# A limit of two on the indirect DMAs that GpSimd has in flight

**Trace summary.** How to read it: one execution, slowest core, us unless ns; L and a number is a source line. 1 busy time by engine, 2 the same in 40 slices (tenths; PEclk the granted TensorE clock), 3 DMA queues, 4 the chain that set the end, 5 groups by cost and what they waited for, 6 DMA issues and landing times. The chain is left out here.

```text
span 1232.9 us, 20385 instructions
## 1 busy us (share of the span) xinstructions
PE 1042.5 (85%) x7308; PEld 967.9 (79%) x7308; DVE 710.1 (58%) x1710; ACT 510.7 (41%) x1074; POOL 353.1 (29%) x537
## 2 busy tenths in 40 slices
PE   0979998369699999996956689999996899998884
PEld 0779998258599999995845579999895899997874
DVE  4557776344278888883366334544442445544786
ACT  2436665132266666662214333333331343333442
POOL 1034455355000000005771000000002255666442
PEclk9999999579889999997986789999997999998998
DMA  5051000012277776752200000000001000000000
GB/s 169 1 211 47 1 2 1 0 65 73 101 232 224 229 246 221 233 184 77 69 2 17 26 1 1 2 1 1 1 1 52 2 1 1 1 1 2 14 27 31
DMA packets 52267, 79.09 MB, mean 64 GB/s; under 512 B 5280, under 2 KB 33568, under 8 KB 52192
## 3 DMA queue, kind: packets, MB, share of 16 engines
q1 hardware_dynamic: 44448, 61.57, 15.6%
q0 software_dynamic: 4912, 14.42, 3.4%
q10 hardware_dynamic: 2832, 2.10, 0.5%
HBM read 59.47 MB, written 18.61 MB: 63 GB/s over the span
## 5 line engine op out<-in xcount | busy, mean ns | idle before, releaser
L76 PE MATMUL bank<-rx_hi,rw_hi 128*128 128x256 f32 x368 | 107.0, 291 | 4.2 <-DVE rw_lo L529 4.2
L78 PE MATMUL bank<-rx_hi,rw_lo 128*128 128x256 f32 x368 | 104.8, 285 | 0.0
L77 PE MATMUL bank<-rx_lo,rw_hi 128*128 128x256 f32 x368 | 104.8, 285 | 0.0
L529 DVE TENSOR_TENSOR rw_lo<-rraw,rw_hi 128x1024 fp32r<-128x1024 f32 x72 | 87.9, 1221 | 11.2 <-ACT rw_hi L489 11.2
L479 POOL DMA_DIRECT2D routed_results<-rys x23 | 16.5, 718 | 240.8 <-DVE rys L552 240.8
L1971 POOL IOTA row_i<- 128x13 int32 x1 | 0.1, 150 | 276.8 <-SPq L765 276.8
L489 ACT ACTIVATE rw_hi<-rraw 128x1024 fp32r<-128x1024 f32 x72 | 75.6, 1050 | 0.5 <-DMA rraw<-w2T 0.4
L76 PEld LDWEIGHTS bank<-rx_hi,rw_hi 128*128 128x128 f32 x368 | 71.3, 194 | 4.6 <-issue 4.6
L956 DVE TENSOR_TENSOR acpt<-bank,acpt 128x512 fp32r<-128x512 f32 x64 | 37.5, 588 | 60.9 <-ACT acpt L891 60.9
L77 PEld LDWEIGHTS bank<-rx_lo,rw_hi 128*128 128x128 f32 x368 | 71.4, 194 | 0.0
L78 PEld LDWEIGHTS bank<-rx_hi,rw_lo 128*128 128x128 f32 x368 | 71.3, 194 | 0.0
(11 more groups left out here) (437 smaller groups left out, 3865.2 us busy)
## 6 DMA issues: line engine op xcount, KB each, us to landing
rraw<-w1T SPq DMA_DIRECT2D x24, 512.0 KB, 5.2
rraw<-w3T SPq DMA_DIRECT2D x24, 512.0 KB, 5.0
rraw<-w2T SPq DMA_DIRECT2D x24, 512.0 KB, 3.9
routed_rows<-zeros SPq DMA_DIRECT2D x12, 512.0 KB, 11.0
rxr<-routed_rows SPq DMA_DIRECT2D x24, 256.0 KB, 4.2
routed_results<-rys POOLq DMA_DIRECT2D x23, 256.0 KB, 4.4
X<-x ACTq DMA_DIRECT2D x4, 512.0 KB, 12.7
out<-X SPq DMA_DIRECT2D x16, 128.0 KB, 1.7
```

The source lines that it names most:

```text
L76: pe.matmul(out, wh, xh, start=first, stop=False)
L77: pe.matmul(out, wh, xl, start=False, stop=False)
L78: return pe.matmul(out, wl, xh, start=False, stop=last)
L529: dve.tensor_tensor(w_lo[:, par, k * DC * F:(k + 1) * DC * F], raw[:, k * DC * F:(k + 1) * DC * F], w_hi[:, par, k * DC * F:(k + 1) * DC * ...
```

**Timings so far.**

| what | before |
|---|---|
| median of 3 runs | 1239.92 us |
| profiled execution | 1234.64 us, span 1232.9 us |
| granted TensorE clock, mean | 0.935 |
| PE, DVE, ACT, POOL busy | 85%, 58%, 41%, 29% |
| 32 scatters start (GpSimd, L1477) | 255.3 to 298.5 us |
| VectorE adds the first shared expert's last block (L350) | from 327.26 us |
| 32 gathers start (L1489) | 563.5 to 604.3 us |
| VectorE adds the second shared expert's last block (L350) | from 634.71 us |
| first statistics of the next stage (L147) | 645.96 us |

**Computes.**

```python
shared = zeros_like(xf)
for i in range(2):                       # two shared experts
    shared = shared + _ffn(xf, sw1[i], sw2[i], sw3[i])
logits = xf @ router_w.T + expert_bias
rw, sel = top_k(logits, 2)
rw = softmax(rw)
onehot = one_hot(sel, 8)
combine = einsum('tk,tke->te', rw, onehot)
# for each expert e: out += combine[:, e] * _ffn(xf, w1[e], w2[e], w3[e])
out = out + shared
...
```

**Change tried.** Two semaphores each take the place of `scattered` and `gathered`. The DMAs count on them in turn, and before each one but the first two, GpSimd waits until all earlier ones of the same semaphore have landed. So at most two are out at a time. The final wait is for both semaphores.

```diff
             (weighed,) = sems(ph, "weighed")
 
+            scattered_by = sems(ph, "scattered_even scattered_odd")
+            gathered_by = sems(ph, "gathered_even gathered_odd")
+
             def scatter(pool):
                 for k in range(2):
                     for i in range(NT):
+                        if k * NT + i >= 2:
+                            pool.wait_ge(scattered_by[i % 2], 16 * ((k * NT + i) // 2))
                         pool.indirect_dma_start(rows_in[:, :], bass.IndirectOffsetOnAxis(ap=pos[:, k, i:i + 1], axis=0),
-                                                XN[:, i * D:(i + 1) * D], None).then_inc(scattered, 16)
-                pool.wait_ge(scattered, 16 * 2 * NT)
+                                                XN[:, i * D:(i + 1) * D], None).then_inc(scattered_by[i % 2], 16)
+                for s in scattered_by:
+                    pool.wait_ge(s, 16 * NT)
...
                 def gather(pool):
                     for i in range(NT):
                         for k in range(2):
+                            if i:
+                                pool.wait_ge(gathered_by[k], 16 * i)
                             pool.indirect_dma_start(back[:, k, i, :], None, rows_out[:, :],
                                                     bass.IndirectOffsetOnAxis(ap=pos[:, k, i:i + 1], axis=0))\
-                                .then_inc(gathered, 16)
-                    pool.wait_ge(gathered, 16 * 2 * NT)
+                                .then_inc(gathered_by[k], 16)
+                    for s in gathered_by:
+                        pool.wait_ge(s, 16 * NT)
```

More of the change, by code:

```diff
@@ L107, in build @@
         free_sems = [nc.alloc_semaphore(f"signal{i}") for i in range(140)]
-        scattered, gathered, stored_results = (nc.alloc_semaphore(n) for n in ("scattered", "gathered", "stored_results"))
+        (stored_results,) = (nc.alloc_semaphore(n) for n in ("stored_results",))
         def sems(ctx, names):
```

**Outcome.** Run time went up by 0.70%.

The changed kernel takes 1246.26 us (median of 10 runs, 1243.13 to 1250.66), beside 1238.33 us for the kernel before (median of 10). The ratio is 1.0070, with a 95% interval from 1.0049 to 1.0091: slower by 6 to 11 us.

The account below looks back on a forecast made before the run. The prediction took gathers, weighings and VectorE's last additions to bound the phase: gathers 8 us later, with slack and slower weighings about 7 us (2.5 if hidden). It took 6 us: 1246 us, range 1239 to 1253.

Parts of the forecast that it names:

- The room of the scatters: Scatters beside the first shared expert: last starts at 298.5 us, VectorE adds the expert's result only from 327.26 us, so they have room.
- Slack at the end: Last weighing ends about 639.23 us, VectorE's second four additions begin near 640.9 us: a slack of 1.7 us.
- The pace of the gathers: Each gather waits for the landing two back: 1.57 us a step in place of 1.31, weighings start 8 us later.
- 0.30 us of idle time: GpSimd's idling between gathers, probably following the wait; if hidden, 1.42 us a step and the phase ends 2.5 us later.
- The weighings: Some fall under VectorE's first four additions, up to 2.86 us in place of 0.93; 4.9 us of additions finish about 1.7.
- The prediction's total of 7 us: Move of the end of the gathers' phase, about 7 us, with nothing later giving it back; 6 us was taken.
- The way to the other side: Waits free, contention falls: gathers land in 2.5 us, cadence stays 1.31 us, time stays 1239.5 us; no separate chance given.

**Why the prediction was right, and which of its terms were mis-sized.**

**The cause.** The change made the kernel 0.70% slower (1.0049 to 1.0091) because a limit of two makes the gathers take 1.61 us a step instead of 1.32, and the gathers begin the chain (gathers, weighings on GpSimd, VectorE's last additions) that the next stage waits for. With the limit on the gathers alone the kernel took 1245.09 us beside 1234.42 us for the kernel before (ratio 1.0094). With three gathers allowed in flight the time was 1236.57 us (ratio 1.0016, interval on both sides of 1), and with one allowed 1289.09 us (one run). The number behind them is the round trip: a gather lands 2.8 us after it starts (2.76 at the median), and GpSimd starts the next 0.26 us after that. Two share 3.0 us, 1.5 us each, while GpSimd on its own issues one every 1.25 us. Three in flight would need only 1.0 us each, which is below what GpSimd can issue, so that limit hardly binds.

**The room of the scatters: right.** The prediction argued that the last scatter starts 29 us before the first shared expert's last additions. In the changed kernel it starts at 303.6 us, 26.7 us before them, and the first gather still comes 308.2 us after the first scatter, as before. With the scatters limited alone, that distance was 308.1 us. The median of that kernel was 4.2 us above the kernel before, at the edge of the measurement (ratio 1.0025, 1.0001 to 1.0049). In its trace 4.6 us of delay stand already at the first scatter, so no cost of the scatters shows; what moves that start is open.

**Slack at the end: right.** The prediction read 1.7 us between the end of the last weighing on GpSimd and the second four additions on VectorE that need it. Its own terms give 1.8 us (636.2 plus four of 1.22 us is 641.1 us). So does the trace: in the changed kernel the first four take 4.83 us, which puts the start of the second four before at about 640.99 us. The changed kernel shows 8.9 us of waiting there instead, and all of the rest of the shift went through.

**The pace of the gathers: mechanism right, term too small.** The prediction forecast 8 us more for the 31 steps; the traces show 49.91 - 40.77 = 9.14 us. It counted a landing of 2.8 us, 0.04 us to wake and 0.30 us of idle time for two steps, 1.57 us each. Two steps measured 3.04 us at the median, 1.52 us each. The idle time does follow the wait, as the prediction thought probable: waking and idling together are 0.26 us where it had 0.34 us. By this the forecast was 0.05 us a step too slow. But it set a steady pace against a mean of before (1.32 us, where the steady pace was 1.25 us), and left out what interrupts the pace: at 1.52 us the 31 steps would be 47.1 us, and 2.8 us more went to interruptions. About 2.0 us of them fall at the latest landing, where GpSimd waited 2.39 us instead of 0.8 us. Another late landing cost 0.4 us, and most of the rest are gathers that took GpSimd 1.2 to 1.9 us instead of 0.94 us, which the kernel before has too.

**The weighings: term left too small.** With the gathers late, GpSimd's weighings run under more of VectorE's additions. The 32 of them took 33.60 us instead of 32.11 us, 1.5 us more. The prediction's total of 7 us leaves about 0.7 us for this (7 - 8 + 1.7). It took the longest weighing of before, 2.86 us, for each one beside the first four additions, and so 1.7 of them; in the trace those beside the additions average 2.08 us, and the 4.8 us touch three of them. These are the weighings that touch the first four additions, in the kernel before (first fence; two are left by then) and after (count, busy us, mean ns):

```profile
L1495 POOL TENSOR_SCALAR back<-back,w 128x256 f32<-128x256 f32 x2 | 3.8, 1890 | 0.0
```

```profile
L1504 POOL TENSOR_SCALAR back<-back,w 128x256 f32<-128x256 f32 x3 | 6.2, 2083 | 0.0
```

A free weighing is 0.92 us. The Trainium skill, in "GPSIMD Engine Reference", section "Key points", says that GpSimd shares its SBUF interfaces with VectorE and contends with VectorE instructions that have two SBUF inputs. The trace agrees: the additions read two such inputs, and the weighings beside them averaged 2.08 us, while 11 weighings just before them averaged 0.99 us.

**The sum.** 9.1 us (gathers) + 0.1 (from the last gather to the first weighing) + 1.5 (weighings) - 1.8 (slack) + 0.1 (wake of VectorE) = 9.0 us, by which the distance from the first gather to the first statistics of the next stage grew. The measured times give 7.9 us by their medians, and the interval is 6 to 11 us. That nothing later gives it back was right within what single traces show: from the first statistics to the end it is 586.9 us before and 589.2 us after.

**The time.** The prediction took 6 us and said 1246 us; 1246.26 us was measured. That is nearer than the terms deserve. It had taken 6 us, between the 7 us of its sum and the 2.5 us that it saw if the 0.30 us of idle time were hidden, without saying why there; the shift was 9.0 us in the trace and 7.9 us between the medians. Its base, the median of 3 runs, was 1239.92 us, and 10 runs put the kernel before at 1238.33 us, so base and shift erred to opposite sides, which is luck. The chances, 0.48 for within 0.5% and 0.47 for slower, fit the 6 us, which are 0.48% of the time. The measured ratio of 1.0070 lies on the slower side of that border, with an interval that just reaches it.

**The way to the other side: it did not happen.** The prediction said that with fewer DMAs out a landing could take 2.5 us, and the pace would stay as it was. Landings stayed at 2.8 us at the median with one, two or three gathers allowed in flight. Even 2.5 us would have kept the pace only with the 0.30 us of idle time hidden: by the prediction's own terms (2.5 + 0.04 + 0.30) / 2 is 1.42 us.

**What to carry to other kernels.**

In these runs a limit of n DMAs in flight paced them at the round trip divided by n, from a DMA's start over its landing to the next start, or at the issuing engine's own interval if that is longer. Take both from the trace before choosing n: here they were 3.0 us and 1.25 us, so three were free and two were not. Compare the delay that results with the slack where the last consumer waits. Add something for late landings: with two allowed in flight a landing of 4.8 us held GpSimd for 2.39 us, with three allowed one of 3.7 us held it for 0.54 us.

**What the runs showed of the hardware that was not expected.**

- A wait that is already met costs GpSimd nothing that shows. With three gathers allowed in flight they still start every 1.25 us with 0.30 us between them, as without any wait.
- Landings don't get faster with fewer gathers in flight. The median was 2.8 us without a limit and with one, two or three allowed in flight, so the gathers didn't slow one another down before.
- Most of a gather's 2.8 us comes after GpSimd has finished its 0.94 us. The Trainium skill, in "DMA: Bandwidth & Descriptors", section "Anatomy of one DMA — SWDGE (gpsimd) path", puts most of a fixed cost of about 2 us on the confirmation that the last byte has landed. In the trace 2.8 - 0.94 = 1.9 us follow GpSimd's part. That is of the same size, but holds the moving of the data too; how it divides no run here shows.
- A few landings are late. The latest took 4.8 us in the changed kernel and 4.6 us with the limit of two on the gathers alone, but 3.7 us in the kernel before and with three gathers allowed in flight, and 3.9 us with one. At a depth of two such a landing stops GpSimd, with waits of 2.39 and 2.13 us. The traces show a coincidence. In all six, every gather that kept GpSimd its usual 0.94 us and yet landed more than 3.0 us after its start (15 in all) was out while a packet of 8 or 16 KB ran in one of two instruction queues. The profile's DMA queues show one between 597 and 606 us of the changed kernel, around the latest landing (queue, packets, MB, share of the 16 engines):

```profile
q8 instruction: 1, 0.02, 0.7%
```

It ran from 600.5 to 601.5 us; the gather started at 597.74 us and landed at 602.56 us. VectorE was idle while GpSimd issued it. Not every such packet has a late landing beside it, and no run changed them, so what makes landings late is not shown.
